# A pre-norm decoder layer on eight cores: exponentials read from PSUM once, joint maxima, a three-chunk MLP, other banks and engines in the drain, and new instruction orders

## The chip, the cores and the metric

One Trainium2 chip, all 8 cores. Each core gets 8 of the 64 batch entries and all weights, and runs the same program on its own data; the cores do not talk to each other. The metric is the device time in microseconds of the slowest core. Cores 0 to 3 are on one die, 4 to 7 on the other.

## The reference

One decoder layer on `x` (64 x 128 x 256): self-attention, cross-attention and a gated MLP whose inputs and weights are rounded to FP4, each behind a layer norm and added to its input.

```python
x = x + attn(layernorm(x))         # q, k, v = split(x @ W_attn + b_attn); 16 heads of 16
                                   # softmax(q k^T / 4 + rel_bias, causal) v; @ W_proj + b_proj
x = x + xattn(layernorm(x), ctx)   # q from x, k and v from ctx; masked softmax; @ Wo.T
x = x + ffn(layernorm(x))
def fp4_linear(x, w):              # both rounded in blocks of 16: scale = max|block| / 6
    return fp4_quant_dequant(x) @ fp4_quant_dequant(w).T
def ffn(x):                        # 256 -> 704 -> 256
    return fp4_linear(silu(fp4_linear(x, w_gate)) * fp4_linear(x, w_up), w_down)
```

## The kernel before

Tokens of one batch entry (128) fill the partitions, so one entry is one tile, called a batch `b` below. The work on a batch is cut into six stages, `L` (layer norm, q, k, v and score maxima of self-attention), `A` (its softmax, values and projection, and the transposed context), `B` (cross-attention up to the values), `C` (its projection, layer norm and rounding), `D` (gate and up products, gating) and `E` (down product, store). Step `t` runs stage `L` of batch `t`, `A` of batch `t - 1`, and so on to `E` of batch `t - 5`: 13 steps, of which only 5, 6 and 7 hold all six stages.

Each engine has its own list of calls, written out by hand in its block (for example `C_xqT(9)`, `max_B0(9)`), and works through it strictly in order. Semaphores tie the lists together. So where a call stands in a list decides what it delays when it waits.

Nearly every float operand is split in two 16-bit halves, a leading one (`hi`) and a remainder (`lo`), and a product takes three matmuls (`PRODUCTS`). ScalarE takes the leading half out of PSUM (`take`, line 680), VectorE the remainder (`rest`, line 1206), and then the bank is free. The eight PSUM banks are two `work` banks shared by a written plan (`USES`), two `score` banks, two `scoreT` banks, `pv`, and `gu`.

Attention goes by units of four heads. For the maxima, TensorE opens a `score` bank with the bias or mask (line 1841), adds the products (1850), and VectorE reduces each bank by itself (`maximum`, line 1241, 128x512 to 128x4). The maxima are transposed and enter the transposed scores in a `scoreT` bank (opened at 1863, 1864 or 1866; products at 1874 and 1881). ScalarE then runs the exponential twice from that bank, to fp16 (`probs_hi`, line 716) and to fp32 (`probs`, line 719). The second waits for the remainder of two units before, since `probs` has two buffers; the bank may be reopened when it ends. GpSimd makes `probs_lo` from both (line 428), and TensorE multiplies with the values into `pv` (1896). VectorE divides (`divide_by_sum`, 1250).

The MLP computes gate and up in four chunks of 176 columns each (`NCH`, `CW`; 352 columns in bank `gu`, line 1915). ScalarE takes the tanh (709), VectorE gates with two operations (1232, 1235), and then the bank is free for the next chunk. Only the last batch uses two banks in turn, `gu` and `pv` (`gu_bank`, line 245).

Rounding to FP4 scales blocks to units (`to_units`, lines 1126 to 1138), adds and subtracts a constant that depends on the size (lines 1151 to 1160), and scales back. Adding, subtracting and scaling back run on GpSimd (lines 391, 394, 397) for x and h, on GpSimd and VectorE for the weights (`round_batch`), and on VectorE alone for h of the last batch (`round_last_h`), which is done in two parts.

The first 33 us load all inputs; SP issues the loads in a written order. The weights are split and rounded while the first batches run.

## Time and profile before

| | us |
|---|---|
| median of 3 runs | 306.08 (305.72 to 306.1) |
| profiled execution, own time | 307.87 |
| its span, first to last instruction, on the slowest core (3) | 306.1 |
| spans of the eight cores | 301.4, 302.7, 298.4, 306.1, 300.3, 299.4, 300.1, 303.7 |
| mean granted TensorE clock of core 3, of core 2 | 0.911, 0.947 |
| busy: TensorE, VectorE, GpSimd, ScalarE | 255.4, 233.7, 183.5, 163.3 |

The profile shows one execution on the slowest core. Busy time is summed by engine; idle time is put down to what ended it. TensorE's matmuls are pipelined, so its busy time is no measure of how fast it streams. The granted clock is 1.0 for 2.4 GHz and 0.5 for 1.2 GHz; a value between is a mean over a stretch that has both.

### The profile page before, as it was taken

The page shows a single profiled execution, that of the slowest core. Times are in us where ns is not written, and L with a number is a line of the kernel's source. Part 1 is how long each engine was busy: PE and PEld are TensorE (multiplying, and loading weights), DVE is VectorE, ACT ScalarE, POOL GpSimd, SP SyncE. Part 2 cuts the span into 40 slices and gives each one's busy share as a digit, 9 for nine tenths or more (in the row PEclk, how much of TensorE's full clock was granted, in tenths as well). Part 3 has the DMA queues.
Part 4 walks back from the last instruction along what each step waited for, and adds up shares of the span by engine and source line. Part 5 has one row for each costly group of instructions (what it writes and reads, how often), then busy time and mean ns, then how long its engine had stood idle before and what let it go on. Part 6 is the DMA issues. An engine that isn't in the chain of part 4 may idle for free.

```text
span 306.1 us, 7867 instructions; the slowest of 8 cores (298.4 to 306.1 us)
## 1 busy us (share of the span) xinstructions
PE 255.4 (83%) x3130; PEld 173.6 (57%) x3130; DVE 233.7 (76%) x525; ACT 163.3 (53%) x368; POOL 183.5 (60%) x229
## 2 busy tenths in 40 slices
PE   0594994997999999999989999998999998776855
PEld 0472472575577656656756776766766674443533
DVE  1899989968627948895897798679868868836793
ACT  3686552654466567476466675556555553521221
POOL 5246959498545293566737958476695584592520
PEclk9997567569779999999999999999999999957989
DMA  5899000000000000000000000000000000000000
GB/s 114 226 279 326 8 3 0 1 2 0 2 2 2 2 2 1 3 2 2 0 2 20 3 2 20 0 2 2 17 2 3 2 17 2 1 20 0 2 17 34
DMA packets 8634, 8.80 MB, mean 29 GB/s; under 512 B 979, under 2 KB 7700, under 8 KB 8598
## 3 DMA queue, kind: packets, MB, share of 16 engines
q1 hardware_dynamic: 8598, 8.30, 9.7%
q8 instruction: 25, 0.41, 0.5%
q14 instruction: 11, 0.09, 0.1%
HBM read 7.25 MB, written 1.05 MB: 27 GB/s over the span
## 4 chain that ended last, share of the span: by engine, by line
PE 54%; DVE 22%; ACT 10%; issue 7%; POOL 5%; DMA 1%; SPq 1%; DVEq 0%; POOLq 0%; ACTq 0%
PE gu L1915 8%; PE scoreT L1881 6%; PE work L1828 6%; PE work L1816 5%; PE work L1934 5%; POOL probs_lo L428 4%; PE pv L1896 4%; PE score L1841 3%; PE work L1804 3%; PE scoreT L1874 3%; PE score L1850 3%; DVE negmax_B L1241 2%; PE scoreT L1863 2%; ACT probs L719 2%; DVE negmax_A L1241 2%
## 5 line engine op out<-in xcount | busy, mean ns | idle before, releaser
L428 POOL TENSOR_TENSOR probs_lo<-probs,probs_hi 128x512 f16<-128x512 f32 x64 | 76.7, 1210 | 51.7 <-ACT probs L719 51.3
L716 ACT ACTIVATE probs_hi<-scoreT 128x512 f16<-128x512 f32 x64 | 38.5, 601 | 30.8 <-PE scoreT L1881 30.7
L719 ACT ACTIVATE probs<-scoreT 128x512 f32<-128x512 f32 x64 | 38.8, 606 | 0.4 <-POOL probs_lo L428 0.4
L1915 PE MATMUL gu<-wgu,xqT 128*128 128x352 f16 x180 | 34.5, 331 | 4.5 <-DVE xqT L1206 2.3
L1915 PEld LDWEIGHTS gu<-wgu,xqT 128*128 128x128 f16 x180 | 16.6, 102 | 15.8 <-DVE mlp L1235 3.9
L1241 DVE TENSOR_REDUCE negmax_A<-score 128x4 bf16<-128x512 f32 x32 | 20.9, 682 | 2.9 <-PE score L1850 2.8
L1934 PE MATMUL work<-wd,hqT 128*128 128x256 f16 (+1 forms) x144 | 19.4, 287 | 3.9 <-DVE hqT L1206 3.9
L1241 DVE TENSOR_REDUCE negmax_B<-score 128x4 bf16<-128x512 f32 x32 | 20.8, 681 | 1.4 <-PE score L1850 1.4
L1934 PEld LDWEIGHTS work<-wd,hqT 128*128 128x128 f16 (+1 forms) x144 | 13.3, 101 | 9.1 <-DVE hqT L1206 4.6
L1232 DVE SCALAR_TENSOR_TENSOR th<-th,gu 128x176 f32<-128x176 f32 x30 | 9.9, 331 | 9.9 <-ACT th L709 9.8
L709 ACT ACTIVATE th<-gu 128x176 f32<-128x176 f32 x30 | 9.6, 319 | 14.8 <-PE gu L1915 14.7
L1816 PE MATMUL work<-xnT_A,split_qk_A 128*128 128x128 f16 x192 | 16.9, 242 | 0.0
L391 POOL TENSOR_TENSOR xqy<-xqy,xc 128x256 f32<-128x256 f32 x8 | 5.8, 723 | 16.9 <-DVE xc L1160 16.9
L1881 PE MATMUL scoreT<-qm_A,khl_A 32*128 32x256 f16 x192 | 15.8, 305 | 0.0
L1816 PEld LDWEIGHTS work<-xnT_A,split_qk_A 128*128 128x128 f16 x192 | 14.4, 110 | 0.2
L1841 PE MATMUL score<-raw_v_A,identb 128*128 128x512 bf16 x32 | 11.0, 410 | 4.0 <-DVE negmax_A L1241 3.1
L1896 PEld LDWEIGHTS pv<-vaug_B,probs_hi 128*128 128x128 f16 x256 | 12.4, 98 | 3.4 <-POOL probs_lo L428 1.4
L1863 PE MATMUL scoreT<-biasT,ident 128*128 128x512 f16 x32 | 13.6, 425 | 0.7 <-ACT probs L719 0.5
L1896 PEld LDWEIGHTS pv<-vaug_A,probs_hi 128*128 128x128 f16 x256 | 12.6, 98 | 2.7 <-POOL probs_lo L428 0.6
L391 POOL TENSOR_TENSOR mlp<-mlp 128x704 f32<-128x704 f32 x7 | 11.7, 1676 | 3.7 <-DVE mlp L1151 3.7
L1896 PE MATMUL pv<-vaug_B,probs_hi 128*128 128x17 f16 x256 | 13.1, 172 | 1.0 <-POOL probs_lo L428 1.0
L1896 PE MATMUL pv<-vaug_A,probs_hi 128*128 128x17 f16 x256 | 13.3, 172 | 0.6 <-DVE att_B L1250 0.3
(236 smaller groups left out, 728.1 us busy)
## 6 DMA issues: line engine op xcount, KB each, us to landing
out<-outt SPq DMA_DIRECT2D x8, 128.0 KB, 1.7
ctxt<-ctx SPq DMA_DIRECT2D x1, 896.0 KB, 10.1
xt<-x SPq DMA_DIRECT2D x1, 768.0 KB, 10.8
mlp<-w_down SPq DMA_DIRECT2D x1, 704.0 KB, 11.3
mlp<-w_gate SPq DMA_DIRECT2D x1, 640.0 KB, 8.4
mlp<-w_up SPq DMA_DIRECT2D x1, 640.0 KB, 9.8
raw_qk_A<-wqk_a SPq DMA_DIRECT2D x1, 512.0 KB, 5.2
raw_qk_B<-wqk_b SPq DMA_DIRECT2D x1, 512.0 KB, 9.6
```

The lines of the kernel that those rows point to most:

```text
L428: nc.gpsimd.tensor_tensor(probs_lo[:, u % 4, :], probs[:, u % 2, :], probs_hi[:, u % 4, :], ALU.subtract).then_inc(sem("probs_lo"), 1)
L716: nc.scalar.activation(probs_hi[:, u % 4, :], scoreT[u % 2][:, :], ACT.Exp).then_inc(sem("probs_hi"), 1)
L719: nc.scalar.activation(probs[:, u % 2, :], scoreT[u % 2][:, :], ACT.Exp).then_inc(sem("probs"), 1)
L1241: nc.vector.tensor_reduce(negmax[OF[s]][:, p, 0:HB], score[p % 2][:, :].rearrange("p (h t) -> p h t", h=HB), AX_X, ALU.max, negate=True).t ...
L1816: last = nc.tensor.matmul(bank[:, c * P:(c + 1) * P], split[OF[s], "qk"][:, wx, k, cols], src[:, sx, k, :], start=(s != "L" and k == 0 and ...
L1828: last = nc.tensor.matmul(bank[:, 0:D], src[:, sx, k, :], w[:, wx, k, :], start=(bias is None and k == 0 and wx + sx == 0), stop=(k == KT ...
L1841: nc.tensor.matmul(score[p % 2][:, :].rearrange("p (h t) -> p h t", h=HB), identb[:, :], mask_rhs, start=True, stop=False)
L1863: nc.tensor.matmul(bank[:, :], ident16[:, :], biasT[:, 0, HB * p:HB * (p + 1), :], start=True, stop=False)
L1881: last = nc.tensor.matmul(scoreT[p % 2][:, 2 * c * P:2 * (c + 1) * P], khl[s][rows, kp, c, :], qm[s][rows, :, qp, c, :], start=False, stop ...
L1896: last = nc.tensor.matmul(pv[:, head * VW:(head + 1) * VW], pr[:, u % 4, h * P:(h + 1) * P], vaug[s][:, vx, head, :], start=(px + vx == 0) ...
L1915: last = nc.tensor.matmul(bank[:, 0:2 * CW].rearrange("p (a f) -> p a f", a=2), xqT[:, sx, k, :], wgu[:, wx, k, :, c * CW:(c + 1) * CW], s ...
L1934: last = nc.tensor.matmul(bank[:, 0:D], hqT[0:w, sx, k, :], wd[0:w, wx, k, :], start=(k == 0 and wx + sx == 0), stop=(k == FT - 1 and (wx, ...
```

## The change

1. ScalarE reads a `scoreT` bank once: the exponential goes to `probs` in fp32, and a new call, `leading_*`, copies `probs` from SBUF to `probs_hi`. `probs` has four buffers instead of two. The bank is free after the exponential. GpSimd's remainder waits for the copy.
2. The two `score` banks are one tensor, and one VectorE instruction reduces both (128x1024 to 128x8). TensorE waits for it once per pair before it reopens the banks.
3. The MLP has three chunks of 256, 256 and 192 columns (up to 512 in a bank).
4. The chunks of the last two batches go to banks that are free by then: `gu`, `score0`, `score1`, and `scoreT0`, `pv`, `scoreT1`.
5. x of the last batch is rounded on VectorE with the negated form that the last h already uses (`round_last_x`, its magnitude by ScalarE), not on GpSimd. Subtracting the constant from the small `tails` weights moves from VectorE to GpSimd.
6. All five lists and the plan of the work banks are written anew, and the order of the loads: the identity, `ctx[0]` and `w_up` come earlier; `wv_b`, the tails, `w_down` and `row` later; the rest of the context is last but one.

The diff, cut to its core; of the lists, one stretch of three engines stands here:

```diff
-NCH = 4
-CW = FF // NCH
+CHUNKS = ((0, 256), (256, 512), (512, 704))
+NCH = len(CHUNKS)
+CW = 256
...
-        probs = sb("probs", [P, 2, HB * P])
+        probs = sb("probs", [P, 4, HB * P])
...
-        score = [pb("score0"), pb("score1")]
+        scores = stack.enter_context(nc.psum_tensor("score", [P, 2 * 512], F32))
+        score = [scores[:, n * 512:(n + 1) * 512] for n in range(2)]
...
+        LAST_BANKS = {(N - 2, 0): gu, (N - 2, 1): score[0], (N - 2, 2): score[1],
+                   (N - 1, 0): scoreT[0], (N - 1, 1): pv, (N - 1, 2): scoreT[1]}
         def gu_bank(b, c):
-            return pv if b == N - 1 and c % 2 else gu
+            return LAST_BANKS.get((b, c), gu)
...
             def probabilities_lo(t, s, p):
-                pool.wait_ge(sem("probs"), k + 1)
+                pool.wait_ge(sem("probs_hi"), k + 1)
...
             def exps(t, s, p):
                 act.wait_ge(sem("scoreT_full"), k + 1)
                 if k >= 4:
+                    act.wait_ge(sem("probs_lo"), k - 3)
+                nc.scalar.activation(probs[:, u % 4, :], scoreT[u % 2][:, :], ACT.Exp).then_inc(sem("probs"), 1)
+
+            def leading_probs(t, s, p):
+                act.wait_ge(sem("probs"), k + 1)
+                if k >= 4:
                     act.wait_ge(sem("pv_done"), k - 3)
-                nc.scalar.activation(probs_hi[:, u % 4, :], scoreT[u % 2][:, :], ACT.Exp).then_inc(sem("probs_hi"), 1)
-                if k >= 2:
-                    act.wait_ge(sem("probs_lo"), k - 1)
-                nc.scalar.activation(probs[:, u % 2, :], scoreT[u % 2][:, :], ACT.Exp).then_inc(sem("probs"), 1)
+                nc.scalar.activation(probs_hi[:, u % 4, :], probs[:, u % 4, :], ACT.Copy).then_inc(sem("probs_hi"), 1)
...
             def maximum(t, s, p):
-                dve.wait_ge(sem("score_full"), k + 1)
-                nc.vector.tensor_reduce(negmax[OF[s]][:, p, 0:HB], score[p % 2][:, :].rearrange("p (h t) -> p h t", h=HB),
-                                        AX_X, ALU.max, negate=True).then_inc(sem("score_free"), 1)
+                dve.wait_ge(sem("score_full"), k + 2)
+                nc.vector.tensor_reduce(negmax[OF[s]][:, p:p + 2, 0:HB],
+                                        scores[:, :].rearrange("p (b h t) -> p b h t", b=2, h=HB), AX_X, ALU.max, negate=True)\
+                    .then_inc(sem("score_free"), 1)
...
             def quantise_x(b):
+                if b == N - 1:
+                    to_units("last", 0, xqy[:, :], xamax, xscale, xinv, 1.0, -1.0)
+                    return
...
+            def round_last_x():
+                round_negated("last", 0, xqy[:, :], xc[:, :])
+                dve.wait_ge(sem("last_round"), 1)
+                nc.vector.tensor_tensor(by_block(xq[:, :], D), by_block(xqy[:, :], D), spread(xscale, P, D), ALU.mult)\
+                    .then_inc(sem("last_done"), 1)
...
             def open_maximum(t, s, pair):
-                    if k >= 2:
-                        pe.wait_ge(sem("score_free"), k - 1)
+                    if k >= 2 and p == pair[0]:
+                        pe.wait_ge(sem("score_free"), k // 2)
```

The lists from the end of step 9 on, before and after (calls in order):

```
ScalarE  before  exps_B0(9) exps_B1(9) exps_B2(9) ah_once(9) C_xqT(9) exps_B3(9) D_tanh_0(10)
ScalarE  after   exps_B0(9) exps_B1(9) leading_B0(9) C_xqT(9) leading_B1(9) ah_once(9) exps_B2(9) leading_B2(9)
                 exps_B3(9) D_tanh_0(10) leading_B3(9)
GpSimd   before  rsqrt_C(9) remainder_B0(9) round_x_0(9) round_x_1(9) round_x_2(9) remainder_B1(9) remainder_B2(9)
                 remainder_B3(9) round_h_0(10)
GpSimd   after   rsqrt_C(9) round_x_0(9) round_x_1(9) round_x_2(9) remainder_B0(9) remainder_B1(9) round_h_0(10)
                 remainder_B2(9) remainder_B3(9)
VectorE  before  C_residual(10) D_gated_2(10) C_quantise(10) E_hT1(10) E_hT0(10) D_gated_3(10) h_units(10)
                 C_xqT(10) h_constants(10) D_gated_0(11) D_gated_1(11) E_store(10) D_gated_2(11) D_gated_3(11)
                 hua_once(11) E_hT0(11) E_hT1(11) hra_once(11) hub_once(11) E_store(11) hrb_once(11)
VectorE  after   C_residual(10) E_hT1(10) h_units(10) E_hT0(10) C_quantise(10) rxl_once(10) E_store(10)
                 h_constants(10) C_xqT(10) D_gated_0(11) D_gated_1(11) hua_once(11) E_hT0(11) D_gated_2(11)
                 E_hT1(11) hub_once(11) hra_once(11) E_store(11) hrb_once(11)
TensorE  before  open_scores_B23(9) scores_B23(9) C_xqT(9) D_gate_up_0(10)
TensorE  after   open_scores_B23(9) C_xqT(9) scores_B23(9) D_gate_up_0(10)
```

## Rows read from the trace of the kernel before

**Rows 1.** Busy time by stretch, core 3: PE, PEld, DVE, ACT, POOL busy; clock; DMA.

```profile
12.00:80.00 68.00, 53.32 (x499) 34.70 (x499) 60.41 (x100) 39.05 (x79) 47.54 (x48) 0.75 0.29 83
80.00:112.00 32.00, 30.66 (x420) 21.13 (x421) 19.96 (x48) 18.38 (x42) 16.64 (x24) 0.89 0.01 2
112.00:249.00 137.00, 128.84 (x1758) 90.62 (x1754) 108.56 (x266) 83.28 (x197) 88.12 (x109) 1.00 0.02 6
249.00:306.10 57.10, 39.91 (x331) 24.95 (x331) 39.79 (x98) 17.25 (x42) 26.14 (x28) 0.88 0.03 10
```

**Rows 2.** Timeline of ScalarE: start, length, line, operation.

```profile
5.84 0.61 ACT L652 ACTIVATE split_v_A<-raw_v_A 128x512 f16<-128x512 f32 x1
...
33.88 0.60 ACT L716 ACTIVATE probs_hi<-scoreT 128x512 f16<-128x512 f32 x1 [2.39 <-PE scoreT L1881]
34.38 0.59 ACT L719 ACTIVATE probs<-scoreT 128x512 f32<-128x512 f32 x1
```

**Rows 3.** Waits of TensorE, 112 to 249 us: waiter, cause, total us, times, longest.

```profile
PE scoreT L1866 <- ACT probs L719: 1.0, 2, 0.5
PE gu L1915 <- DVE mlp L1235: 1.0, 2, 0.6
...
PE scoreT L1863 <- ACT probs L719: 0.5, 2, 0.4
```

**Rows 4.** Instruction groups by form: count, busy us, mean ns, idle time before them.

```profile
L1241 DVE TENSOR_REDUCE negmax_B<-score 128x4 bf16<-128x512 f32 x32 | 20.8, 681 | 1.4 <-PE score L1850 1.4
...
L391 POOL TENSOR_TENSOR mlp<-mlp 128x704 f32<-128x704 f32 x7 | 11.7, 1676 | 3.7 <-DVE mlp L1151 3.7
...
L1232 DVE SCALAR_TENSOR_TENSOR th<-th,gu 128x176 f32<-128x176 f32 x30 | 9.9, 331 | 9.9 <-ACT th L709 9.8
...
L1312 DVE SCALAR_TENSOR_TENSOR outt<-work,raw_qk_B 128x256 f32<-128x256 f32 x8 | 3.4, 422 | 3.9 <-PE work L1934 3.9
...
L680 ACT ACTIVATE xqT<-work 128x256 f16<-128x256 f32 x8 | 3.1, 384 | 10.2 <-PE work L1804 9.9
...
L1261 DVE TENSOR_REDUCE seen<-maskt 128x8 f32<-128x1024 f32 x1 | 1.2, 1220 | 0.0
...
L1184 DVE TENSOR_TENSOR mlp<-mlp,wc 64x512 f32<-64x512 f32 x1 | 0.7, 682 | 0.0
```

**Rows 5.** The load of the remaining context: its issue, and its time to landing.

```profile
18.00 0.79 SPq L334 DMA_DIRECT2D ctxt<-ctx  x1
...
ctxt<-ctx SPq DMA_DIRECT2D x1, 896.0 KB, 10.1
```

**Rows 6.** The chain that ended last, from 249 us: start, length, what.

```profile
275.72 1.44 PE work L1828 x6
...
279.96 0.34 DVE xqy L1278
...
281.73 0.30 DVE xc L1157
...
283.93 0.90 DVE hamax L1126
...
286.43 0.41 DVE xqT L1206
...
286.88 1.08 PE gu L1915 x6
...
290.17 0.91 PE pv L1915 x6
...
292.16 0.63 DVE hamax L1126
...
300.43 0.61 DVE hqT L1206
```

**Rows 7.** Busy time by stretch for core 2, columns as in Rows 1.

```profile
12.00:80.00 68.00, 52.09 (x566) 34.37 (x570) 58.06 (x97) 40.91 (x83) 51.94 (x55) 0.87 0.28 81
```

**Rows 8.** Waits over the whole span, ScalarE for the transposed x.

```profile
ACT xqT L680 <- PE work L1804: 9.9, 5, 3.6
```

1242 lines of the change are left out of this document (634 added, 608 removed), and 24 rows, old and new, of the table USES.

## The prediction

> **What bounds the kernel now.** I read the busy time by stretch first, because shares over the whole span mix stages with different limits [rows 1]. Between 12 and 80 us VectorE is busy 60.4 of 68 us: it rounds the MLP weights beside the first batches, and TensorE waits for it at a mean granted clock of 0.75. From 80 to 249 us TensorE is busy 159.5 of 169 us; VectorE has 128.5 and ScalarE 101.7 there, so they matter only through the moment at which they hand something over. From 249 us nothing is full: TensorE has 39.9 and VectorE 39.8 of 57 us [rows 1], and dependent steps hand over one after another. So the time is a start set by VectorE, a middle set by TensorE's own work, and a drain set by latency. I then read the waits of TensorE in the middle, the durations of each operation that is added or removed, and the chain of the drain; each stands with its rows where it is used.
>
> The profiled execution took 307.87 us, of which 306.1 are its span and 1.8 lie around it. The median of the runs shown is 306.08, 1.8 below that execution. I make the sum on the profiled one and take the difference off the median. A measurement of this kernel tells about 0.2% (0.6 us) from no change.
>
> **The change part by part.**
>
> **Exponentials.** Today a unit's two exponentials both read the score bank; the second starts 0.50 us after the first and ends 0.59 us later [rows 2], and only then may TensorE reopen the bank. Afterwards the bank is free when the first ends, about 0.5 us sooner, and with four buffers instead of two the exponential no longer waits for the remainder of two units before. The copy that replaces the second exponential needs the first to be finished. The nearest row, a copy of the same 128x512 from SBUF, took 0.61 us against 0.60 for the exponential [rows 2], so ScalarE's busy time rises by about 64 x 0.01 = 0.6 us, and a copy listed right behind its exponential ends at 0.60 + 0.61 = 1.21 instead of 1.09 us. ScalarE is busy 83.3 of 137 us in the middle [rows 1], so I cost that at nothing; without that cover it would be 64 x 0.12 = 7.7 us. A page speaks against the copy: the Trainium skill, VectorE: DVE Perf Modes, section on the trn2 errata for SBUF-source operations, gives ScalarE 224 fixed cycles from SBUF against 172 from PSUM. That would be an estimated 43 ns a copy, 2.8 us for 64, and, if all of it lay on the path, a sum 2.2 us later; the row shows a quarter of that difference. TensorE's waits for the second exponential are 1.0 and 0.5 us in the middle [rows 3]; I take 1.0 of these 1.5 as gone.
>
> **Maxima.** 64 reductions of 128x512 at 0.681 us become 32 of 128x1024. From PSUM that size is not in the trace. One of 1024 elements from SBUF took 1.22 [rows 4], two of today's 1.36. Bounds: nothing gained to 0.3 us a pair; I take 0.1, near the SBUF row less the overlap of two neighbours. What is lost: the first bank is held until the joint pass ends, some 0.6 us longer, and the pass waits for both banks.
>
> **MLP in three chunks.** TensorE streams the same columns (4 x 352 against 512 + 512 + 384), so its own work stays. VectorE's gating of a batch goes from 4 x 2 operations of 0.33 us (2.65) to four of 0.42 and two of 0.35 (2.4) [rows 4], and the bank `gu` changes hands three times instead of four. TensorE waited 1.0 us for that hand-over in the middle [rows 3]; I take half as gone.
>
> **Start.** Seven pairs of maxima lie between 12 and 80 us: 7 x 0.1 = 0.7 us off VectorE. One rounding pass of the tails batch (0.682, rows of 64x512) [rows 4] goes to GpSimd, which is busy 47.5 of 68 us and so covers it; there it would cost about what VectorE paid if it were late. Together 1.4 us, taken in full because VectorE sets this stretch. Bounds: 0, if TensorE's slow-clock work is what ends last there, and 3.5, if half of VectorE's 7.6 idle us goes with the new order. On SP's queue each load is moved: identity, `ctx[0]` and w_up go forward, wv_b, the tails and w_down back, the rest of ctx behind them. The critical one is wv_b: ahead of its end stand 5.8 MB (the transfers listed up to it) where the rest of ctx now has 5.9; that transfer was issued at 18.0 us and took 10.1 [rows 5], so wv_b should land near 28 us, when ScalarE comes to it. I cost the loads at nothing; a miss would stand ahead of the first mask transpose and cost what it is late.
>
> **Middle.** TensorE's idle time from 112 to 249 us is 137 - 128.8 = 8.2 us [rows 1]. From the parts above 1.0 + 0.5 goes, and 0.5 more for the new order, which was made with earlier releases to work with: 2.0 us. Bounds: 5.5 (two thirds of the idle time) and -3 (the new order makes waits as long as a third of what it had).
>
> **Drain.** Three pieces, each walked through the new lists with today's durations.
> First, up to the end of the last batch's cross-attention projection, today at 275.72 + 1.44 = 277.16 [rows 6]. GpSimd now rounds x of step 9 ahead of that step's first remainder (one remainder sooner), but takes the first rounding pass of h (1.68) [rows 4] ahead of the last two remainders; TensorE now holds `C_xqT(9)` ahead of `scores_B23(9)`; banks of the scores take the last chunks, so no chunk waits for gating. I take 0.5 us gained, between 2.5 and -2.
> Second, from there to the last batch's first gate product, today 286.88 - 277.16 = 9.7 us [rows 6]. The new order of VectorE is residual and moments 1.14, two `hqT` remainders 0.93, `h_units` 2.5 (283.93 to 286.43), quantising up to the units 1.75 (279.96 to 281.73), then ScalarE's magnitude 0.43, three VectorE passes at 0.4 instead of three GpSimd ones, transposes 0.3, ScalarE 0.39, VectorE 0.45, hops 0.2: 9.3 us, so 0.4 gained. `h_units(10)`, now ahead of `C_quantise(10)`, eats what the shorter rounding saves.
> Third, from the first gate product to the end, today 306.1 - 286.88 = 19.2. A wide chunk takes 0.91 x 512 / 352 = 1.3 (the six products at 290.17 [rows 6]); tanh 0.38 (ScalarE's 128x256 [rows 4]), gating 0.84. The second chunk is gated at +3.9 instead of the third at +5.3 (292.16 - 286.88), the first units at +5.9, then `hqT`, the third chunk's gating 0.7, its units 1.2, the first rounding 2.2, storing 0.42, the last rounding 1.05: +12.6, where today that ends at 300.43, +13.55 [rows 6]. The rest, 5.7, stays: 18.2, so 1.0 gained.
> Together 1.9; bounds 4.5 and -2.
>
> Sum: 1.4 + 2.0 + 1.9 = 5.3 us. 307.87 - 5.3 = 302.6 for an execution like the profiled one, and 306.08 - 5.3 = 300.8 for the median.
>
> **The rivals.**
> *The clock comes back sooner.* The same program on core 2 had a granted clock of 0.87 from 12 to 80 us [rows 7] where core 3 had 0.75, and ended at 298.4 instead of 306.1. In that stretch TensorE got through 566 products there against 499 here [rows 1, 7], in about the same busy time. If shorter stalls of VectorE let the slowest core warm as core 2 did, about 5 of those 7.7 us come on top: 295.8. Against it: the same lists ran on all eight cores and most still cooled. By the Trainium skill, TensorE: Matmul & The Clock Gate, Part 1, "the default state is throttled, and activity releases the throttle"; by that rule, denser products at the start give this time, and the two cores agree with it. Chance 0.2.
> *Nothing comes out of it.* The joint maximum holds the first bank 0.6 us longer. Where TensorE comes to reopen it in that time it waits; nine of the 32 passes would take back 9 x 0.6 = 5.4, and it ends at 306. For: in the start TensorE reached these banks early. Against: the new order puts several products between a maximum and the next opening. Chance 0.12.
> *Slower: copies held up in ScalarE's queue.* 14 of the 64 copies follow their exponential directly; between the others stand takes of other products. In five places `C_xqT` stands ahead of a copy, and ScalarE waited for those transposes 9.9 us in five times, 2.0 each and 3.6 at most [rows 8]; `ah_once`, which waits for VectorE, stands so in two more. The held copy delays GpSimd's remainder, and that the values, the division and the next projection. From the third hold of 2.0 us on the path the gain is gone; with four it ends near 300.8 + 4 x 2.0 = 308.8. Against: an exponential stood behind these takes before, and the copy is the later-needed half. Chance 0.18.
>
> **How the numbers follow.** The forecast case has 0.5, with 297 to 304.5 as its own range. It is the likeliest, so 300.8 is predicted. The independent bounds of the three stretches put about 7 us to either side; about a tenth of all the chance lies below 293.5 (the clock) and a tenth above 308.5 (the held copies), so the range is 293.5 to 308.5. Faster by over 0.2% (below 305.5): 0.47 of the forecast, 0.2 of the clock, 0.06 of the third: 0.73. Within 0.2%: 0.08. Slower (above 306.7): 0.18 and a little of the others: 0.19.
>
> **What would show it.** The second exponential should be gone from TensorE's waits; joint maxima near 1.25 us; the third chunk's gating of the last batch some 4 us after the first gate product's start plus the first units; the last first gate product some 9.3 us behind the projection. TensorE's idle time in the middle should be near 6 us. Wrong, if ScalarE's copies carry long waits ahead of GpSimd's remainders, or if the joint maximum takes 1.36 us or more with TensorE waiting behind it, or if the start is no shorter.

## The result, and the profile after

The changed kernel took 295.6 us where the kernel before took 305.9 beside it: ratio 0.965, 95% interval 0.959 to 0.970. Measured once more on another chip the ratio was 0.969 (0.965 to 0.974). The forecast was 300.8, so the direction was right and the time lies in the range, but the gain, 10.3 us by the medians and 10.8 by the ratio, is about twice the 5.3 of the sum. A few executions ran slower on one die or on some cores: the ratios leave them out, the median of 295.6 has one (317.2) among its four, and of `e1_two_reads` and `e9_copy_behind`, whose profiles were such, only the middle stage is used below.

First the stretches of the slowest core (columns as in Rows 1):

```profile
12.00:80.00 68.00, 52.13 (x566) 35.18 (x566) 58.69 (x93) 43.21 (x89) 49.85 (x47) 0.85 0.29 82
80.00:112.00 32.00, 31.55 (x474) 22.89 (x468) 24.03 (x55) 22.82 (x54) 20.07 (x29) 1.00 0.01 3
112.00:249.00 137.00, 129.67 (x1726) 89.04 (x1724) 112.46 (x254) 82.45 (x188) 91.12 (x115) 1.00 0.02 6
249.00:291.40 42.40, 27.46 (x188) 15.29 (x188) 26.04 (x60) 11.47 (x25) 15.04 (x13) 0.80 0.04 13
```

Against [rows 1] TensorE issues 566 products between 12 and 80 us instead of 499, at a granted clock of 0.85 instead of 0.75, and the next stretch is at full clock. Fixed windows mix different work from here on, so I mark the stages by something both kernels do eight times: VectorE's remainder of the transposed x (C_xqT). Timeline of VectorE, before (first and sixth):

```profile
112.42 0.42 DVE L1206 SCALAR_TENSOR_TENSOR xqT<-work,xqT 128x256 f16<-128x256 f32 x1 [0.89 <-ACT xqT L680]
...
248.90 0.42 DVE L1206 SCALAR_TENSOR_TENSOR xqT<-work,xqT 128x256 f16<-128x256 f32 x1 [1.03 <-ACT xqT L680]
```

and after:

```profile
101.32 0.43 DVE L1300 SCALAR_TENSOR_TENSOR xqT<-work,xqT 128x256 f16<-128x256 f32 x1 [1.12 <-ACT xqT L688]
...
231.40 0.39 DVE L1300 SCALAR_TENSOR_TENSOR xqT<-work,xqT 128x256 f16<-128x256 f32 x1
```

**Start** is up to the first of these, **middle** from the first to the sixth, **drain** from the sixth to the end. On this core the start gained 11.1 us, the middle 136.5 - 130.1 = 6.4, and the drain lost 2.8 (57.2 to 60.0): 14.7 of span between these two executions, more than the medians differ, because the profiled execution of before was 1.8 above its median and that of after 2.1 below. Over all eight cores the start fell from 107.9 (104.5 to 112.4) to 100.2 (99.4 to 101.3), while the middle is 130.1 on every core (136.5 before). TensorE's busy time in the middle, before and then after:

```profile
112.40:248.90 136.50, 128.44 (x1745) 90.22 (x1742) 108.46 (x265) 82.88 (x196) 87.70 (x106) 1.00 0.02 6
```

```profile
101.30:231.40 130.10, 125.47 (x1719) 87.33 (x1717) 105.79 (x238) 82.89 (x189) 87.86 (x109) 1.00 0.02 6
```

Its idle time fell from 8.1 to 4.6 us. Its busy time fell by 3.0; the instruction groups of that stretch give 0.9 of it to the wide chunks (before, then after; the x90 hold both widths):

```profile
L1915 PE MATMUL gu<-wgu,xqT 128*128 128x352 f16 x120 | 21.2, 313 | 1.2 <-DVE mlp L1235 1.0
```

```profile
L1972 PE MATMUL gu<-wgu,xqT 128*128 128x512 f16 (+1 forms) x90 | 20.3, 362 | 0.0
```

Little of it moved behind the sixth mark: by the groups of the stretch, eight products left the middle (two openings of maxima, 0.8 us, and six others, 0.3), and some small ones of the values came in. So about 1 us of the middle's 6.4 at most went over into the drain, and about 1 us of the fall in busy time is not traced to a group. From the sixth mark to the end of the last projection TensorE's busy time did rise, from 22.0 to 24.9 us, but there the new lists have all three chunks of the last batch but one, where the old had two of four: as many columns more as in 12 of the old products, an estimated 2.1 us at 21.2 / 120 each. The groups of the changed operations, whole span:

```profile
L725 ACT ACTIVATE probs<-scoreT 128x512 f32<-128x512 f32 x64 | 36.3, 594 | 18.2 <-PE scoreT L1935 17.9
L732 ACT ACTIVATE probs_hi<-probs 128x512 f16<-128x512 f32 x64 | 39.0, 629 | 0.4
...
L1336 DVE TENSOR_REDUCE negmax_B<-score 128x8 bf16<-128x1024 f32 x16 | 19.5, 1218 | 2.0 <-PE score L1904 1.6
```

A copy from SBUF takes 35 ns more than an exponential from PSUM; a joint maximum takes 1.22 us where two took 1.36 [rows 4]. TensorE's waits in the window of [rows 3]:

```profile
PE score L1904 <- DVE qm_B L1317: 1.0, 3, 0.4
...
PE scoreT L1920 <- ACT probs L725: 0.7, 1, 0.7
PE score L1895 <- DVE negmax_A L1336: 0.6, 1, 0.6
```

The wait for `gu` is gone and that for the exponentials has fallen from 1.5 to 0.7 in this window; the 0.7 lies behind the sixth mark, and in the middle as marked none is left. These named waits are a small part of the gain.

### The profile page after: what moved, and what is told of

Same layout as the page of the kernel before. It is cut to its first block, busy times and chain, and to the rows that moved or that the text cites. A ratio compares the mean times of both kernels' runs of the same rounds, so it can differ in the third digit from the quotient of the medians.

```text
span 291.4 us, 7766 instructions; the slowest of 8 cores (286.9 to 291.4 us)
## 1 busy us (share of the span) xinstructions
PE 244.7 (84%) x3082; PEld 165.5 (57%) x3082; DVE 225.8 (77%) x477; ACT 166.6 (57%) x361; POOL 182.1 (62%) x227
## 3 DMA queue, kind: packets, MB, share of 16 engines
q1 hardware_dynamic: 8598, 8.30, 10.3%
## 4 chain that ended last, share of the span: by engine, by line
PE 59%; DVE 18%; POOL 7%; ACT 4%; DMA 4%; issue 4%; SPq 2%; POOLq 0%; DVEq 0%
PE gu L1972 8%; PE work L1870 6%; PE scoreT L1935 6%; PE work L1882 6%; PE pv L1950 5%; PE work L1991 5%; PE score L1895 4%; DMA raw_qk_B<-wqk_b 4%; PE work L1858 3%; POOL probs_lo L438 3%; PE scoreT L1928 3%; PE score L1904 3%; DVE negmax_B L1336 2%; PE scoreT L1917 2%; PE scoreT L1918 2%
## 5 line engine op out<-in xcount | busy, mean ns | idle before, releaser
L725 ACT ACTIVATE probs<-scoreT 128x512 f32<-128x512 f32 x64 | 36.3, 594 | 18.2 <-PE scoreT L1935 17.9
L732 ACT ACTIVATE probs_hi<-probs 128x512 f16<-128x512 f32 x64 | 39.0, 629 | 0.4
L1972 PE MATMUL gu<-wgu,xqT 128*128 128x512 f16 (+1 forms) x114 | 27.1, 376 | 0.5 <-DVE xqT L1300 0.5
L1991 PE MATMUL work<-wd,hqT 128*128 128x256 f16 (+1 forms) x144 | 21.2, 305 | 6.7 <-DVE hqT L1300 6.7
L1336 DVE TENSOR_REDUCE negmax_B<-score 128x8 bf16<-128x1024 f32 x16 | 19.5, 1218 | 2.0 <-PE score L1904 1.6
L1336 DVE TENSOR_REDUCE negmax_A<-score 128x8 bf16<-128x1024 f32 x16 | 19.5, 1221 | 1.6 <-PE score L1904 1.5
L1972 PEld LDWEIGHTS gu<-wgu,xqT 128*128 128x128 f16 x114 | 10.9, 100 | 10.2 <-DVE xqT L1300 1.1
L688 ACT ACTIVATE hqT<-work 128x256 f16<-128x256 f32 (+1 forms) x16 | 7.6, 489 | 13.1 <-PE work L1981 13.0
L1895 PE MATMUL score<-bias_q,identb 128*128 128x512 bf16 x32 | 10.2, 403 | 3.8 <-DVE negmax_A L1336 3.8
L1935 PE MATMUL scoreT<-qm_B,khl_B 32*128 32x256 f16 x192 | 13.4, 271 | 0.0
```

The costliest lines, as they stand in the source:

```text
L725: nc.scalar.activation(probs[:, u % 4, :], scoreT[u % 2][:, :], ACT.Exp).then_inc(sem("probs"), 1)
L732: nc.scalar.activation(probs_hi[:, u % 4, :], probs[:, u % 4, :], ACT.Copy).then_inc(sem("probs_hi"), 1)
L1336: nc.vector.tensor_reduce(negmax[OF[s]][:, p:p + 2, 0:HB], scores[:, :].rearrange("p (b h t) -> p b h t", b=2, h=HB), AX_X, ALU.max, negat ...
L1895: nc.tensor.matmul(score[p % 2][:, :].rearrange("p (h t) -> p h t", h=HB), identb[:, :], mask_rhs, start=True, stop=False)
L1935: last = nc.tensor.matmul(scoreT[p % 2][:, 2 * c * P:2 * (c + 1) * P], khl[s][rows, kp, c, :], qm[s][rows, :, qp, c, :], start=False, stop ...
L1972: last = nc.tensor.matmul(bank[:, 0:2 * (c1 - c0)].rearrange("p (a f) -> p a f", a=2), xqT[:, sx, k, :], wgu[:, wx, k, :, c0:c1], start=(k ...
```

## The experiments

All ratios are to runs of the kernel before on the same chip. Start and drain are means over the eight cores (least to greatest start), worked out from the marks above; drain here ends where VectorE begins to form the last output. A middle is given as a range where the cores differ.

| kernel | ratio (95%) | start | middle | drain |
|---|---|---|---|---|
| before | 1 | 107.9 (104.5 to 112.4) | 136.5 | 54.5 |
| changed | 0.965 (0.959, 0.970) | 100.2 (99.4 to 101.3) | 130.1 | 55.8 |
| e24_changed_again | 0.969 (0.965, 0.974) | 100.3 (99.3 to 101.4) | 130.1 | 56.9 |
| e1_two_reads | 1.008 (1.004, 1.012) | | 135.1 | |
| e9_copy_behind | 0.998 (0.995, 1.000) | | 134.4 | |
| e16_pairs_new_order | 0.999 (0.996, 1.003) | 107.1 (104.7 to 109.1) | 135.1 to 138.8 | 55.0 |
| e2_split_maxima | 0.960 (0.957, 0.963) | 100.7 (99.2 to 101.6) | 130.1 | 56.4 |
| e3_order_alone | 1.001 (0.997, 1.004) | 109.2 (106.5 to 112.0) | 134.9 to 135.8 | 54.6 |
| e5_old_loads | 0.971 (0.966, 0.975) | 101.6 (99.0 to 106.0) | 130.1 | 56.2 |
| e8_one_read_old_order | 1.011 (1.006, 1.016) | 109.3 (104.9 to 112.1) | 136.9 to 138.1 | 55.4 |
| e15_pairs_old_order | 1.045 (1.038, 1.052) | 108.6 (105.6 to 110.5) | 144.0 to 147.6 | 56.1 |
| e10_joint_old_order | 1.008 (1.004, 1.012) | 109.3 (108.2 to 111.9) | 138.6 | 53.1 |
| e11_chunks_old_order | 1.039 (1.031, 1.047) | 108.0 (107.4 to 110.1) | 139.6 | 61.4 |
| e4_parts_old_order | 1.043 (1.040, 1.047) | 110.0 (109.1 to 111.7) | 143.4 to 145.0 | 59.8 |
| e19_warm_start | 0.969 (0.962, 0.976) | 102.5 (98.9 to 104.9) | 130.1 | 56.9 |
| e20_warm_before | 1.014 (1.005, 1.023) | 112.1 (109.3 to 114.6) | 136.5 | 53.6 |
| e23_early_residual | 0.966 (0.961, 0.970) | 102.7 (101.3 to 104.4) | 130.1 | 54.7 |
| e17_tail | 0.976 (0.963, 0.989) | 100.7 (99.4 to 103.3) | 130.1 | 56.9 |
| e22_tail_warm | 0.974 (0.963, 0.985) | 102.8 (99.9 to 107.1) | 130.1 | 56.8 |
| e21_tail3 | 0.978 (0.971, 0.986) | 103.1 (100.0 to 107.5) | 130.1 | 57.0 |

### Which part carries it: parts undone in the new order

Both exponentials read PSUM again (here and in the excerpts below `...` stands for lines left out, mostly waits):

```diff
 def exps(t, s, p):
...
+    nc.scalar.activation(probs_hi[:, u % 4, :], scoreT[u % 2][:, :], ACT.Exp).then_inc(sem("probs_hi"), 1)
     nc.scalar.activation(probs[:, u % 4, :], scoreT[u % 2][:, :], ACT.Exp).then_inc(sem("probs"), 1)
 def leading_probs(t, s, p):
...
-    nc.scalar.activation(probs_hi[:, u % 4, :], probs[:, u % 4, :], ACT.Copy).then_inc(sem("probs_hi"), 1)
+    return
```

> The changed kernel with one part undone: both exponentials read PSUM again, back to back, and the bank of the scores comes free after the second (four probability buffers stay; the copies' places in ScalarE's list are empty). The changed kernel took 295.6 us. If the order of the work brought the gain, this stays within 1 us of it: 295 to 296.7. If the early release of the scores' banks filled TensorE's waits, as the prediction's term of 1.0 us has it, it gives 296.6, and if it carried most of the 3.5 us by which TensorE's idle time in the middle fell, 298 to 299, with TensorE waiting for the second exponential again.

The whole gain is gone (1.008). No case had that: a part that the prediction priced at 1.0 us carries more than ten. TensorE's waits for the second exponential are back in the middle (core 3):

```profile
PE scoreT L1919 <- ACT probs L728: 1.5, 3, 0.6
PE scoreT L1916 <- ACT probs L728: 1.3, 3, 0.7
```

These are 2.8 of the 5.0 us by which the middle is longer. Next the maxima, two passes of one bank in the place of a joint one:

```diff
-dve.wait_ge(sem("score_full"), k + 2)
-nc.vector.tensor_reduce(negmax[OF[s]][:, p:p + 2, 0:HB], scores[:, :].rearrange("p (b h t) -> p b h t", b=2, h=HB), AX_X, ALU.max, negate=True)
+for n in range(2):
+    dve.wait_ge(sem("score_full"), k + 1 + n)
+    nc.vector.tensor_reduce(negmax[OF[s]][:, p + n, 0:HB], score[n][:, :].rearrange("p (h t) -> p h t", h=HB), AX_X, ALU.max, negate=True)
...
```

> The changed kernel with one part undone: each joint maximum of two banks is two passes over one bank again, in the same place of VectorE's list, and each bank is released by its own pass. 32 passes of about 1.22 us become 64 of 0.68, so VectorE has 32 x 0.14 = 4.5 us more work, about 1.0 of it in the start and 0.9 in the drain's beginning. If VectorE sets the start and the passes are on its path, 296.6 to 297.5; if order alone brought the gain, 295 to 296; if the joint pass costs by holding the first bank, 294 to 295.

No loss: 0.960, the middle the same to 0.1 us, the start 0.5 longer at most. The total, 294.6, lies in the range of the third case, but no stage shows a gain. The joint maximum is worth nothing that can be told here. With both undone:

> The changed kernel with both of these parts undone at once (two exponentials from PSUM, maxima bank by bank): what is left of the change is the new order of all engines, the new order of the loads, the three chunks and the tail. If order brought most of the 10.3 us, 296 to 298. If the two parts brought most, 302 to 305. The prediction's own split (parts 1.0 + 0.7 of 5.3) gives 297.3 from the measured 295.6.

Its edit is the two above together. It takes what the kernel before takes (1.001), more than any of its cases had. So the new lists, the new loads, the chunks and the tail are together worth nothing without the single read. The loads alone, put back (two of the moves):

```diff
-sp.dma_start(ctxt[:, 0, :], ctx[0]).then_inc(sem("ctx0_in"), 16)
...
+sp.dma_start(ctxt[:, 0, :], ctx[0]).then_inc(sem("ctx0_in"), 16)
 load_weight(2)
+sp.dma_start(rowf[:, :, :], c_row).then_inc(sem("row_in"), 16)
 load_batch(GATE, w_gate)
```

> The changed kernel with the loads in the order of the kernel before; all lists of the engines stay. If the new order of the loads carried a part of the start's 7.7 us (mean over the cores), this gives 298 to 303 and a start some 3 to 7 us later; if the loads are hidden in either order, 295 to 296.5; if GpSimd's and ScalarE's lists, which follow the loads, stall on the weights that now land last, more than 303.

Six cores start at 99.0 to 100.8, as with the new loads, so the order of the loads is hidden there, as the prediction said. Two start near 106; the same kind appears below with the new loads, where the clock is looked at.

### Why the single read carries it: the bank, or the place of the copy

The copy goes directly behind its exponential. The bank is still free after one read, but ScalarE's queue holds two passes in one place again:

```diff
 def exps(t, s, p):
...
     nc.scalar.activation(probs[:, u % 4, :], scoreT[u % 2][:, :], ACT.Exp).then_inc(sem("probs"), 1)
...
+    nc.scalar.activation(probs_hi[:, u % 4, :], probs[:, u % 4, :], ACT.Copy).then_inc(sem("probs_hi"), 1)
 def leading_probs(t, s, p):
...
-    nc.scalar.activation(probs_hi[:, u % 4, :], probs[:, u % 4, :], ACT.Copy).then_inc(sem("probs_hi"), 1)
+    return
```

> The changed kernel with the copy moved: each exponential still reads PSUM once and frees the bank at once, but its copy stands directly behind it in ScalarE's list, so the second exponential of a pair starts 0.6 us later and what is listed behind waits for the copy, as it did with two reads. Two reads back to back took 307.2 us (about 12 more than the changed kernel), its start 110.1 to 112 us and its middle 135.0. If that was the bank, which was held until the second read, this kernel gives 294.5 to 297. If it was the place in ScalarE's queue (the second pass ahead of what others wait for), 303 to 308 with a start near 110 and a middle near 135.

0.998: the place decides. Taken in this order, the bank is worth 135.1 - 134.4 = 0.7 us in the middle and the place 134.4 - 130.1 = 4.3; in the whole time, by the ratios, the bank 1.0% (about 3 us, measured over two chips) and the place 3.3% or 10 us. Is it the second exponential of a pair that comes late, or what is listed behind the pair? Exponential, exponential, copy, copy:

```diff
 def exps(t, s, p):
...
     nc.scalar.activation(probs[:, u % 4, :], scoreT[u % 2][:, :], ACT.Exp).then_inc(sem("probs"), 1)
+    for n in (k - 1, k) if p % 2 else ():
...
+        nc.scalar.activation(probs_hi[:, (u - k + n) % 4, :], probs[:, (u - k + n) % 4, :], ACT.Copy).then_inc(sem("probs_hi"), 1)
```

> The changed kernel with the copies placed behind the second exponential of each pair: exponential, exponential, copy, copy in ScalarE's list, and nothing between. The copy directly behind its own exponential cost 10.1 us (305.8 against 295.6): start 106 to 108 and middle 134.4 us in place of 100 and 130.1. Between the two kernels two things differ: the second exponential of a pair comes 0.6 us sooner, and the takes listed behind a pair come up to 1.2 us sooner. If the second exponential's time counts, this kernel is near the changed one: middle 130 to 131.5, total 295 to 298. If it is the takes behind the pair that were held up, middle 133.5 to 135, total 303 to 306.

0.999, so it is what stands behind the pair. The window of this kernel's middle (core 3):

```profile
108.80:243.90 135.10, 127.11 (x1722) 87.26 (x1720) 107.35 (x238) 81.49 (x188) 87.41 (x109) 1.00 0.02 6
```

ScalarE is no busier than in the changed kernel (81.5 against 82.9 us) and TensorE idles 8.0 us instead of 4.6. No wait of TensorE in this middle names the exponentials, so the bank is free in time and the 5.0 us are lost all the same. The copies are the same work; early in the queue they stand 0.6 to 1.2 us ahead of the takes of TensorE's products that are listed behind them. No single wait carries it: TensorE's largest one in this stretch is 1.1 us in two times, for qm_B, which VectorE makes from such a take. In the changed kernel a copy starts up to 5.2 us after the end of its exponential. That ScalarE fills with it time in which it would have waited for TensorE is the likely reading, and was not followed copy by copy. A second exponential from PSUM in the place of the late copy was not run either, so what the place is worth while the bank is still held stays open.

### The parts alone in the old order

One read with the copy directly behind; the two copies behind a pair; the joint maximum in the second pass's place; three chunks with the fourth's calls left out; and all three parts (the first, third and fourth) at once. The edits are those of the change itself without its new lists; for the first, third and fourth:

```diff
-nc.scalar.activation(probs[:, u % 2, :], scoreT[u % 2][:, :], ACT.Exp).then_inc(sem("probs"), 1)
+nc.scalar.activation(probs_hi[:, u % 4, :], probs[:, u % 4, :], ACT.Copy).then_inc(sem("probs_hi"), 1)
...
+if p % 2 == 0:
+    return
+nc.vector.tensor_reduce(negmax[OF[s]][:, p - 1:p + 1, 0:HB], scores[:, :].rearrange("p (b h t) -> p b h t", b=2, h=HB), AX_X, ALU.max, negate=True)
...
-NCH = 4
+CHUNKS = ((0, 256), (256, 512), (512, 704))
...
-D_gate_up_3(4)
```

> The kernel before with one part: one exponential from PSUM, the copy directly behind it; order, loads, maxima and chunks as before (306.1 us). If early release of the bank is worth much in any order, 299 to 303. If it is worth what the prediction said, 305. If the copy's 0.12 us on each of 64 pairs lies on the path, or the second unit of a pair starting 0.1 us later does, 307 to 313. With all three parts this order took 320.9; if this part is what lost that, 318 to 322.

> The kernel before with one part: one exponential from PSUM, and the two copies behind the pair's second exponential; order, loads, maxima and chunks as before (306.1 us, start 108 to 112, middle 136.5). Both banks of a pair are free after 1.1 us in place of 2.2. With the copy behind its own exponential the middle was 136.9 to 138.1 and the total 309.5. If early exponentials bring the gain in any order, 298 to 302 and a middle near 132. If only the freedom to list the copy far behind brings it, 306 to 310 and a middle of 136 to 138.

> The kernel before with one part: joint maxima of two banks in the place of the second pass of each pair; all else as before (306.1 us). VectorE has about 4.5 us less work (32 pairs of 1.36 become 1.22). If that counts in the start, 304 to 305.5. If the first bank, held some 0.6 us longer, and the pass that waits for both banks stand on the path, 308 to 315; at 320 this part would be what the three parts lost in the old order.

> The kernel before with one part: the MLP in three chunks (the fourth's calls left out, the others where they stood); all else as before (306.1 us). All three parts in the old order took 320.9, 14.8 us more; one read alone took 3.4 more and the joint maximum alone 2.6, so 8.8 remain. If they belong to the chunks in places meant for four, 313 to 316. If the parts do harm only together, 304 to 307. By the prediction's term (0.5 gained, hand-over three times instead of four) 305.5.

> The kernel before with three parts of the change and nothing else: one exponential from PSUM with the copy right behind it, joint maxima (in the place of the second pass of a pair), three chunks (the fourth chunk's calls left out); orders of engines and loads as before. The kernel before took 306.1 us. If the parts bring the gain by themselves, 297 to 300; by the prediction's terms (1.0 + 0.7 + 0.5) 303.9; if the parts are worth something only in an order made for them, 305 to 308, since the copy adds 0.12 us to each of 64 pairs of ScalarE and the first bank is held 0.6 us longer.

Every one loses: 1.011, 1.045, 1.008, 1.039, and 1.043 together; losses as large as those of the pairs and of all three parts (13 to 15 us) were in none of their cases. None of them is a gain by itself, in start or middle, and each has its own place. The pairs show how (TensorE's waits in the middle of `e15_pairs_old_order`, core 3):

```profile
PE pv L1898 <- POOL probs_lo L428: 5.4, 6, 2.8
```

In the old lists TensorE takes the first unit's values soon after the pair; GpSimd's remainder, 1.2 us each, now starts behind both exponentials and a copy, and TensorE stands for it: 5.4 of the 10.0 us by which that core's middle is longer. The chunks lose 6.9 of their 11.9 us in the drain, where TensorE waits for the transposed h and x (its waits from 247 us):

```profile
PE work L1922 <- DVE hqT L1200: 7.1, 3, 3.9
PE gu L1903 <- DVE xqT L1200: 3.7, 2, 2.8
```

### The start: order or clock

Where the starts of one and the same list differ by core, the clock differs. `e21_tail3` has the changed kernel's start; stretches of its core 0 and then of its core 3:

```profile
70.00:80.00 10.00, 9.70 (x139) 6.25 (x139) 6.46 (x13) 7.30 (x17) 9.36 (x11) 1.00 0.01 2
...
70.00:80.00 10.00, 9.68 (x67) 5.35 (x65) 6.72 (x13) 3.87 (x10) 7.92 (x9) 0.50 0.01 2
```

Core 0 reaches its first mark at 100.9, core 3 at 107.5. In the three kernels with the changed kernel's lists in the start, one of them with the old loads, that show the slower kind (`e5_old_loads`, `e21_tail3`, `e22_tail_warm`) eight cores were at 0.50 to 0.58 there and started at 105.5 to 107.5, mean 106.4; the other sixteen at 99.0 to 101.9, mean 100.6. In the other three executions with these lists (the changed kernel twice, `e17_tail`) no core was. The two kinds are 5.8 us apart. What comes first is seen some 15 us earlier. TensorE of the changed kernel, core 3, behind a wait of 0.68 us:

```profile
55.23 0.39 PE L1917 MATMUL scoreT<-biasT,ident 128*128 128x512 f16 x1 [0.68 <-ACT probs L725]
55.46 0.38 PE L1918 MATMUL scoreT<-biasT,ident 128*128 128x512 f16 x1
55.72 0.39 PE L1917 MATMUL scoreT<-biasT,ident 128*128 128x512 f16 x1
```

and of `e21_tail3`, core 3, at the same place behind the same wait (both cores at 1.00 from 50 to 55 us, this one at 0.66 from 55 to 60):

```profile
56.16 0.43 PE L1917 MATMUL scoreT<-biasT,ident 128*128 128x512 f16 x1 [0.68 <-ACT probs L725]
56.39 0.63 PE L1918 MATMUL scoreT<-biasT,ident 128*128 128x512 f16 x1
56.81 0.63 PE L1917 MATMUL scoreT<-biasT,ident 128*128 128x512 f16 x1
```

The same products, with the same operands ready, take 0.63 us instead of 0.38; 0.9 us of delay has become 1.8 by the normalised x, and more behind it. The clock is a cause there and not only a mark of lateness. Then I tried to keep TensorE warm with products that nothing reads, placed in its waits (in both kernels, otherwise unchanged; two places of the kernel before):

```diff
+def warm(bank, n):
+    for _ in range(n):
+        nc.tensor.matmul(bank[:, :].rearrange("p (h t) -> p h t", h=HB), identb[:, :], bias_q[:, 0:HB, :], start=True, stop=True)
...
+warm(pv, 4)
 L_mT(0)
...
+pe.wait_ge(sem("wT_copied"), 2)
+warm(gu, 10)
 open_maxima_L23(1)
```

> The kernel before with 18 more products on TensorE that nothing reads (128x512, into a bank that is free then), put into three of its waits for maxima in the start: 4 and 4 near 27 and 29 us, 10 ahead of the wait of 3.1 us at 49.3 us. The output is the reference's. If the clock made the slowest cores late, the granted clock of 50 to 70 us rises from 0.5 to 0.65 towards 1, the eight cores' first transposed x draws together near 104 to 106 us (it was 104.5 to 112.4), and the total is 300 to 303. If order and VectorE set the start whatever the clock, 305.5 to 307. If the added products are themselves in the way, 307 to 309.

> The changed kernel with 22 more products on TensorE that nothing reads, put into four of its waits in the start: 6, 6 and 4 between 21 and 31 us, 6 near 60 us. The clock between 20 and 50 us was 0.57 to 0.83 of full. If the clock still costs the changed kernel in its start, the first transposed x comes at 97 to 99 us instead of 100 to 101.3 and the total is 292.5 to 294. If VectorE sets this stretch, as the prediction had it, start and total stay within 0.7 us of 295.6. If the products are in the way, 296.5 to 298.

Neither gained. In the kernel before, the maxima of 46.3 us came at 49.7 on core 3: the products stood in the way by 3.4 us. There the warmer clock gave back about as much by 97 us; on the mean of the cores it did not, and the start came 4.2 us later. In the changed kernel one core ran the start at 0.98 and came to its first mark at 98.9, 1.3 us ahead of the mean without these products, which is about what the clock still costs by this one core; the others came at 100.9 to 104.9, six of them at a clock of 0.83 or 0.84 from 70 to 80 us, and whether the products or that clock delayed them is not told apart. And the wait for the normalised x near 60 us, taken away by moving three calls:

```diff
+A_residual(1)
 batch_to_units(DOWN)
 piece_remainders(2)
 round_batch(TAILS, 0)
-A_residual(1)
...
+rsqrt_A(1)
 remainder_A0(2)
 remainder_A1(2)
-rsqrt_A(1)
...
 leading_A1(2)
+normalise_A(1)
 magnitude_batch(DOWN)
```

> The changed kernel with three calls of the start moved: VectorE adds the first residual and takes its moments ahead of the 4.1 us in which it brings w_down to units, GpSimd takes that batch's inverse deviation ahead of two remainders, ScalarE normalises behind the copies of the first pair. In the changed kernel the moments came at 59.2 us, the normalised x at 61.6, and TensorE waited 2.3 us for it. If this wait is on the path, the first transposed x comes 2 to 3 us sooner (97 to 99.5 us) on every core, none falls to half clock between 60 and 80 us, and the total is 292.5 to 294 where the changed kernel on the same chip has 295.6. If VectorE's own work sets the stretch, the same time as the changed kernel within 0.7 us. If w_down's units now come late, 1 to 2 us slower.

> The changed kernel as it is, on the chip of the next run. If the gain in the start is the order's, all eight cores reach the first transposed x at 99 to 102 us as in its first profile, and the median is 294.5 to 296.5. If the clock decides, some cores stand near 106 us with 0.5 to 0.6 granted between 70 and 80 us, and since the slowest core counts, the median is 297 to 300.

The changed kernel again had all eight cores at 99.3 to 101.4, as in the first case, though its median, 296.7, lies just above that case's range. With the calls moved the start was 2.4 us longer, near the third case; whether w_down's units are the reason was not looked into. The total does not tell the two apart (0.966 and 0.969).

### The drain

The chain of the changed kernel from the last projection on, answering [rows 6]:

```profile
260.14 0.83 PE work L1882 x6
...
262.79 0.80 DVE hamax L1220
...
265.94 4.11 PE work L1991 x18
270.05 0.63 PE work L1858 x2
...
271.60 1.48 PE scoreT L1972 x6
```

The units of h (from 262.79) stand ahead of the quantising, and a down product of 4.11 us ahead of the last transposes; it ended 0.7 us after the rounded x was there (269.35). Three other lists for it: the quantising first and the down product behind two chunks; the same with ten products that nothing reads in the gap; the quantising first and the down product left in the gap. VectorE's and TensorE's lists of the first, in excerpt:

```diff
 E_hT1(10)
-h_units(10)
+C_quantise(10)
 E_hT0(10)
-C_quantise(10)
 rxl_once(10)
+C_xqT(10)
+h_units(10)
...
-E_down(10)
 C_xqT(10)
 D_gate_up_0(11)
 D_gate_up_1(11)
+E_down(10)
```

In the second `warm(gu, 10)` stands ahead of `C_xqT(10)`; in the third `E_down(10)` stays where it was and VectorE's `E_hT0(10)` is ahead of `C_quantise(10)`.

> The changed kernel with its tail listed in another way: in the last batch's steps VectorE quantises x before it brings h of the batch before to units, and TensorE makes the last transposes of x and two chunks of gate products before the down product of that batch. From the trace of the changed kernel: units of h stood 2.5 us ahead of the quantising (262.71 to 265.2 us), and the down product 4.1 us (265.94 to 270.05) ahead of the transposes. If these two held the tail, the last first gate product starts near 268.2 instead of 271.6 and the total is 291.5 to 293. If the clock sets the tail (0.79 granted from 249 us), 294.5 to 296.5; if the h of the batch before now comes late, 296 to 298.

> The changed kernel with the other order of the tail and, as the only difference to that run, ten products that nothing reads ahead of the last transposes of x, where TensorE had stood idle for 4.85 us. Without them the first two chunks of the last gate products took 2.74 and 2.58 us. If the idle gap cooled TensorE, they take near 1.5 us each, the stretch from the eighth transposed x to the end falls from 20.9 to about 18.5 us, and the total is 293 to 295. If those products were slow for another reason, nothing moves: 296 to 299.

> The changed kernel with a third order of the tail: VectorE quantises the last x ahead of the units of the batch before, as in the second, but the down product of that batch stays ahead of the last transposes on TensorE, and its operand is finished before the quantising, so that the product fills the gap. Then the last first gate product starts near 268 us on a core that stood at 271.6, with TensorE warm: 1.5 us for it instead of 2.7, the stretch from the seventh transposed x to the end 34 us instead of 37.5, and the total 291.5 to 293.5. If the down product ends late at a slow clock (4.1 us), the gain is half: 293.5 to 295. If what stands behind (units and rounding of the batch before) sets the end, 295 to 297.

None is faster. In `e17_tail` the last transposes come 4 us sooner and the first gate products take almost twice as long, on all eight cores (TensorE, core 3):

```profile
265.85 0.69 PE L1858 MATMUL work<-ident,xq 128*128 128x128 f32 x2 [4.85 <-DVE xq L1387]
267.47 2.74 PE L1972 MATMUL scoreT<-wgu,xqT 128*128 128x512 f16 x6 [0.94 <-DVE xqT L1300]
```

With the ten products, done in 2.3 us, every core idled 2.7 us before the transposes, and the cores divide (`e22_tail_warm`, core 0 and then core 1):

```profile
265.70 0.44 PE L1858 MATMUL work<-ident,xq 128*128 128x128 f32 x2 [2.69 <-DVE xq L1387]
267.07 2.74 PE L1972 MATMUL scoreT<-wgu,xqT 128*128 128x512 f16 x6 [0.94 <-DVE xqT L1300]
...
271.82 0.44 PE L1858 MATMUL work<-ident,xq 128*128 128x128 f32 x2 [2.69 <-DVE xq L1387]
273.20 1.47 PE L1972 MATMUL scoreT<-wgu,xqT 128*128 128x512 f16 x6 [0.94 <-DVE xqT L1300]
```

Five cores took 2.74 us and three 1.47, the three that had started at 105.5 to 107.1. What decides between them is not shown, and the median did not gain. With the down product in the gap the gate products took 1.47 us on five cores and 1.84 to 1.89 on three, and the next thing is late (`e21_tail3`, core 0, TensorE):

```profile
262.95 2.23 PE L1991 MATMUL work<-wd,hqT 128*128 128x256 f16 x18 [1.78 <-DVE hqT L1300]
...
267.79 1.47 PE L1972 MATMUL scoreT<-wgu,xqT 128*128 128x512 f16 x6 [0.93 <-DVE xqT L1300]
...
276.86 1.54 PE L1981 MATMUL work<-ident,mlp 128*128 128x128 f32 x6 [5.33 <-POOL mlp L407]
```

GpSimd's rounding of the batch before now ends at 276.8 and everything behind waits for it: from the seventh mark to the last output 37.7 us, where the changed kernel took 34.5 on that core and 37.5 on core 3.

## Where the prediction was right, and why it failed

The direction and the range held, but the gain is about twice the sum: start and middle together brought 14.1 us on the mean of the cores where 3.4 were reckoned, and the drain lost where it was to gain. In the main one step failed: ScalarE's copy was priced at nothing, and its place in ScalarE's list is worth most of what was gained.

**Start: the term of 1.4 us was mis-sized; it measured 7.7 (mean of the cores).** The step that failed is "taken in full because VectorE sets this stretch", and with it the bound of 3.5. (Half of VectorE's 7.6 idle us is 3.8, not 3.5.) The one row behind it that was tested, the maxima (0.7 of the 1.4), was worth 0.5 at most. With only ScalarE's copies moved up the start is 107.1, so 6.9 of the 7.7 hang on their place, and not on VectorE's work. The rival of the clock had about the right price and half of the story: the cold kind of start costs 5.8 us, and the changed kernel's cores had none between 70 and 100 us; but the best core of before, at 0.90 from 12 to 100 us, still started at 104.5, 4.3 later than the mean of after at 0.86 to 0.92. By that one core some 4.3 us are order and some 3.4, on the mean core, go with the clock; this split is an estimate. `e16_pairs_new_order` points the same way: its five cores at 0.86 to 0.88 from 12 to 100 us started at 104.7 to 107.6. That the time lies so near this rival's 295.8 is luck: it kept the middle at 2.0 and gave the drain a gain. The page "TensorE: Matmul & The Clock Gate" of the Trainium skill, Part 1, has activity as what releases the throttle; the start agrees (566 products at 0.85 against 499 at 0.75 between 12 and 80 us on core 3), but added products alone did not bring a gain.

**Middle: the term of 2.0 was mis-sized; it measured 6.4, of which 1 at most went into the drain.** TensorE's idle time came to 4.6, not 6. The step that failed is in the exponentials: I priced the copy at nothing, the early bank at 1.0 and the order at 0.5. The bank measured 0.7 here, near that. Missed was that a pass that no longer needs the bank can be listed elsewhere, and that the middle hung on ScalarE's order, not on its busy time (4.3 us). I had asked which waits name the exponentials [rows 3], 1.5 us, and not which takes stand behind the second one. That TensorE's own work stays was wrong by 0.9 us: 90 wide products were cheaper than 120.

**Drain: 1.9 gained was forecast; 2.8 was lost on the profiled core, 1.3 on the mean of the cores.** Of the three pieces the first, up to the projection, lost 1.3 instead of gaining 0.5; the walk did not reckon with the 2.9 us by which TensorE's busy time rose there, mostly gate products that stood behind the projection before. The second took 271.60 - 260.97 = 10.6 us, not 9.3: the walk left out the down product ahead of the transposes, which took 4.11 us at a granted clock of 0.68 from 261 to 271.6 us and ended last, 0.7 us behind the rounded x; the rest is spread over the steps. The third took 19.8, not 18.2, by the clock: the last down product, on core 0 and then on core 3,

```profile
281.93 2.23 PE L1991 MATMUL work<-wd,hqT 128*128 128x256 f16 x18 [0.34 <-DVE hqT L1300]
...
284.72 3.71 PE L1991 MATMUL work<-wd,hqT 128*128 128x256 f16 x18 [0.34 <-DVE hqT L1300]
```

took 1.5 us more on core 3, and on core 0 this piece was 18.3. On cores 0, 4 and 6, where the first gate product took 1.47 us and the last down product 2.23, the drain up to the last output was 54.1 us, 0.4 shorter than the mean before; on the others it was 56.7 to 57.1.

**Rivals.** The third, copies held up in ScalarE's queue, did not come true: TensorE waited 0.2 us for a remainder in the middle. The queue does decide, but the other way round: not takes that hold up copies, but copies that hold up takes. Listed ahead of the takes, the same copies cost all of the gain, 10 us. The second, that the joint maximum holds the first bank, was right in the old order (2.6 us lost in time, the middle 2.1 longer) and without effect in the new one. What the Trainium skill, "VectorE: DVE Perf Modes", section on the trn2 errata, gives for a ScalarE pass from SBUF makes an estimated 43 ns more a copy; the trace has 35 between the copy and the exponential, near it. It spoke against the change, and no loss from it shows: ScalarE was busy 82.9 of 130.1 us in the middle.

**What would have shown it.** The second exponential did leave TensorE's waits in the middle, joint maxima took 1.22 us, and the start was shorter. "Order" was worth 0.5 us in my sum; it is worth nothing without the single read (1.001) and all of the gain together with it.

## What to carry to other kernels

When one of two passes is freed from a scarce buffer, ask not only what the buffer gains but what the engine's in-order queue gains: the freed pass can be listed elsewhere, and here that was worth about three times the earlier release (10 us against 3, taken in the order of these experiments). Test parts and lists both ways, since parts that each lose alone in the old order (by 0.8 to 4.5%) and lists that are worth nothing without the single read gave 3.5% together. In a stretch where TensorE has gaps, price each product at both clock levels before trusting a walk, and ask what cools when work is taken out of a gap.

## What was not expected of the hardware

The clock splits identical cores: with the same lists in the start, eight of 48 cores, all in three of six executions, ran the stretch from 70 to 80 us at about half clock and came 5.8 us later, and the slowest of a run's eight cores is what counts. The same gap does not do the same to every core: behind 4.85 us of idling the next products took 2.74 us on all eight, behind ten unread products and 2.7 us of idling 2.74 on five and 1.47 on three. And the middle of the changed kernel's lists, all at full clock, repeats to 0.1 us from core to core and chip to chip (130.07 to 130.17), so that a few tenths can be told there where totals scatter by 1%.
